# Edge features' products of a gated graph layer, split over two row groups of 64 partitions

## The chip, the cores and the metric

The kernel runs on one core of a Trainium2 chip. The metric is the device time of one execution in microseconds (us); lower is better. TensorE multiplies a stationary operand of up to 128 rows by 128 columns with a moving operand and adds into PSUM, which has eight banks of 128 x 512 fp32. VectorE (DVE), ScalarE (ACT), GpSimd (POOL) and SyncE (SP) are the other engines; each runs its own stream of instructions, and semaphores order them.

## The reference

Two graph layers on 2500 nodes of 256 features and 80000 edges sorted by destination. The first is relational; the second is gated, and the change lies in it:

```python
ei = jnp.concatenate([x[src], edge_attr], axis=-1)      # 256 + 64 features per edge
core = jnp.maximum(ei @ W1 + b1, 0.0) @ W2 + b2
gate = jax.nn.sigmoid(ei @ Wg + bg)
msg = gate * core
agg = jax.ops.segment_sum(msg, dst, num_segments=x.shape[0])
out = layernorm(agg + x) * gamma + beta
```

`edge_attr` has 64 features, so its share of `ei @ W1` (the pre-activation) and of `ei @ Wg` (the gate) is a product over 64 terms.

## The kernel before, in words

**Layer 0** walks over 125 groups of 640 edges. For each, POOL gathers rows of x, DVE builds weighted one-hot matrices, and TensorE sums into windows of 32 nodes (line 709). Between them, for each of 20 node tiles of 125 rows, TensorE mixes the sums (lines 669 to 681). `mix_x` begins such a tile with a matmul of one row: `ones_f[0:1]` against the bias row (line 669, fp32, which the hardware runs as two passes), between the matmuls of 128 rows of lines 709 and 671. At the end of a tile, `table` (line 699) forms x1 @ [W1 | Wg] and writes it to a table in HBM with 512 columns per node.

**Layer 1** walks over 313 chunks of 256 edges (two tiles of 128; the last chunk has one tile). POOL gathers 512 numbers per edge from the table into `rows`. The stream of each engine is written out as ticks, one chunk per tick, ten ticks to a period. In a tick TensorE runs, in this order:

1. `turn_rows` (line 825): four fp32 transposes of 128 x 128, which add the gathered pre-activation rows, turned, to what the previous tick's edge products left in PSUM bank 0 or 1.
2. `edge_products` of the next chunk (lines 804 to 815): eight matmuls, described below.
3. `second_product` of the previous chunk (lines 839 to 841): twelve matmuls with 256 moving columns, relu(pre) @ W2 in three fp32r terms.

Once in ten ticks it also runs `sums` (line 780), the one-hot product that adds 20 tiles of messages by node. Its stationary operand has 32 columns, and four such products go to the four column groups of the array. A few transposes (lines 790, 769) carry the sums on.

For the edge features, DMA loads the 64 feature rows of a group twice, into partitions 0 to 63 and 64 to 127 of `edge_f` (line 366). ACT rounds all 128 partitions to `edge_r` (line 534). DVE then overwrites the lower 64 partitions with the low part (line 1117, the function `split_lo`, two halves per group). The weights `we` hold W1's and Wg's edge rows twice in the same way, and `we_hi` and `we_lo` are their high and low parts on all 128 partitions. So one matmul over 128 rows with `we_hi` gives (high + low) x high, and one with `we_lo` gives (high + low) x low: two matmuls, four terms. Per chunk that is four matmuls with 256 moving columns of edges for the pre-activation (line 808, two halves of the output features by two weight parts, into bank 0 or 1) and four with 256 moving columns of weights for the gate (lines 813 and 814, two tiles of edges by two weight parts, into bank 2 or 3).

**Order.** A tick's edge products wait for `edge_split` (DVE's low part of a new group) and for `lo_ready` and `pre_ready` of two chunks ago, which free the banks. Their last matmul raises `z_ready`. DVE waits for it before it adds the gate's gathered rows (line 1204), ACT before it overwrites `edge_r` (line 533). PE's waits stand in its own stream, so everything behind them in the tick waits too. In DVE's and ACT's streams each step of a chunk stands in a fixed place of the tick as well: the gate (1204, then the sigmoid at 596), the relu (587), the low part of the hidden layer (1211), the message (1195).

Of the kernel before, what the change touches and what calls it, by code (L numbers as in the profile page):

```python
# [5 lines left out]
F32 = mybir.dt.float32  # L6
F32R = mybir.dt.float32r
# [5 lines left out]
P = 128  # L13
# [13 lines left out]
def build(nc, x, xT, src, dst, etype, edge_T, basis, comp, loop_w, bias0,  # L27
          W1, b1, W2, b2, Wg, bg, gamma, beta, out):
    N, D = x.shape
    G = src.shape[0]  # L30
    TILES = G * GROUP
    DE = edge_T.shape[0]
    NB, NR = basis.shape[0], comp.shape[0]
    C = D // P
# [11 lines left out]
    GE = GROUP * P  # L46
# [5 lines left out]
    with ctx:  # L52
        def sb(name, shape, dt=F32):
            return ctx.enter_context(nc.sbuf_tensor(name, shape, dt))
# [4 lines left out]
        bank = [ctx.enter_context(nc.psum_tensor(f"bank{i}", [P, 512], F32)) for i in range(8)]  # L59
# [27 lines left out]
        we_hi = sb("we_hi", [P, 2 * D], F32R)  # L87
        we_lo = sb("we_lo", [P, 2 * D], F32R)
# [41 lines left out]
            x1T = sb0("x1T", [P, C, NODE_TILE])  # L130
        edge_f = sb("edge_f", [P, 2, GE])
        edge_r = sb("edge_r", [P, 2, GE], F32R)
        h_hi = sb("h_hi", [P, 2, C, 2 * P], F32R)
        h_lo = sb("h_lo", [P, 2, C, 2 * P], F32R)
        msg = sb("msg", [P, QUAD * GROUP, D])
# [56 lines left out]
        def static(v):  # L192
            return isinstance(v, int)
# [83 lines left out]
        def chunk_at(k, i, lag):  # L277

            at = k - lag  # L280
            if static(i) and not 0 <= PER * i + at < CHUNKS:
                return None
            return PER * i + at, at % PER, i + at // PER
# [4 lines left out]
        def group_at(k, i, lag, tile):  # L288

            at = chunk_at(k, i, lag)
            for four in range(QUAD):
                if at and at[1] == chunk_of(four * GROUP + tile):
                    g = QUAD * at[2] + four
                    return None if static(g) and g >= G else (g, four, at[2])
            return None
# [11 lines left out]
        def width_of(u):  # L308
            return TILES - WIDE * u if static(u) and u == CHUNKS - 1 else WIDE
# [5 lines left out]
        def edge_slots(ten):  # L315

            return ten * WIDE % (2 * GROUP)
# [329 lines left out]
        def _(pe):  # L647
# [124 lines left out]
            def layer1(windows):  # L772
# [21 lines left out]
                def edge_products(k, i, lag):  # L794

                    u, ten, _ = chunk_at(k, i, lag)
                    width = width_of(u)
                    if at := group_at(k, i, lag, 0):
                        pe.wait_ge(edge_split, 2 * (at[0] + 1))
                    if not (static(u) and u < 2):  # L800
                        pe.wait_ge(lo_ready, u - 1)
                        pe.wait_ge(pre_ready, u - 1)
                    at = edge_slots(ten)
                    pair = edge_r[:, :, :].rearrange("p q e -> p (q e)")
                    edges = pair[:, at * P:(at + width) * P]
                    for c in range(C):
                        for part in (we_hi, we_lo):
                            pe.matmul(bank[ten % 2][:, c * 2 * P:(c * 2 + width) * P], part[:, c * P:(c + 1) * P], edges,  # L808
                                      start=(c == 0 and part is we_hi), stop=False, skip_group_check=True)
                    for j in range(width):  # L810
                        lhs = pair[:, (at + j) * P:(at + j + 1) * P]
                        to = bank[2 + ten % 2][:, j * D:(j + 1) * D]
                        pe.matmul(to, lhs, we_hi[:, D:2 * D], start=True, stop=False)  # L813
                        last = pe.matmul(to, lhs, we_lo[:, D:2 * D], start=False, stop=True)  # L814
                    last.then_inc(z_ready, 1)

                def turn_rows(u, ten, it):
# [27 lines left out]
                def tick(k, i, beat):  # L845
                    if at := chunk_at(k, i, 0):
                        turn_rows(*at)
                    if chunk_at(k, i, -1):
                        edge_products(k, i, -1)
# [31 lines left out]
                for b in range(2):  # L881
                    pe.matmul(bank[4 + b][:, :], we_hi[:, 0:P], we_hi[:, :]).then_inc(core_open, 1)
                edge_products(0, 0, 0)
                ticks(pe, tick)
                if windows == 1:
# [12 lines left out]
        def _(dve):  # L898
# [214 lines left out]
            def split_lo(g, q, half):  # L1113

                dve.wait_ge(edge_hi, g + 1)
                at = slice(half * GE // 2, (half + 1) * GE // 2)
                dve.tensor_tensor(edge_r[DE:P, q, at], edge_f[DE:P, q, at], edge_r[DE:P, q, at].bitcast(F32),  # L1117
                                  ALU.subtract).then_inc(edge_split, 1)

# [43 lines left out]

            def layer1(windows):
                split_lo(0, 0, 0)
                split_lo(0, 0, 1)
                split_lo(1, 1, 0)
                split_lo(1, 1, 1)
                dve.wait_ge(sum1_begun, NT)  # L1170
# [152 lines left out]
```

## Time and profile before

| | |
|---|---|
| median of 3 runs | 1816.0 us (1815.3 to 1816.29) |
| the profiled execution | 1821.94 us, its span 1820.0 us |
| PE busy | 1538.6 us, 85% of the span, 12004 matmuls |
| PEld busy | 1421.2 us, 78% |
| DVE, POOL, ACT busy | 1153.8, 1221.9, 757.0 us |
| granted TensorE clock, mean | 0.91 of full speed |

PE is TensorE's matmuls and PEld its loads of the stationary operand, which may run beside a matmul. The ends of matmuls are modelled by the profiler, and neighbouring matmuls overlap in the records, because one fills the array while the one ahead of it still drains. So what one matmul adds is the distance from its end to the end of the one ahead, not its recorded duration. A record's end is its start plus its duration.

### The profile page before, as it was taken

What the parts mean: (1) busy time and instruction counts of PE and PEld (TensorE: products, weight loads), DVE (VectorE), ACT (ScalarE), POOL (GpSimd) and SP (SyncE); (2) the same over time, 40 slices, a digit from 0 to 9 for tenths busy, and PEclk for the clock granted to TensorE, in tenths of its full rate; (3) what the DMA queues carried; (4) which work ended last, traced back from release to release, by engine and by line L of the source; (5) the groups of instructions that cost most, each with busy time, mean ns of one, the idle gap of its engine ahead of it and who ended that gap; (6) DMA issues with size and microseconds to landing.
All of it is one profiled execution on the core that took longest, in us unless ns stands there. A gap on an engine that the chain in (4) does not pass through costs nothing.

```text
span 1820.0 us, 38028 instructions
## 1 busy us (share of the span) xinstructions
PE 1538.6 (85%) x12004; PEld 1421.2 (78%) x12004; DVE 1153.8 (63%) x2503; ACT 757.0 (42%) x1307; POOL 1221.9 (67%) x1257
## 2 busy tenths in 40 slices
PE   4777677667767766877999999999999999999996
PEld 4666566566666655665999999999999999999995
DVE  5444344434434343343878787878888888888885
ACT  3000000000000000003666666667778777777775
POOL 7777777777777777773766666666666666666661
PEclk8688789888868888887999999999999999999998
DMA  5344344344434433444887777777777777777771
GB/s 165 102 116 116 111 116 117 109 114 120 116 112 116 116 112 113 117 118 135 251 228 219 221 221 223 219 222 221 226 224 224 222 223 217 216 220 222 217 222 56
DMA packets 155531, 307.35 MB, mean 169 GB/s; under 512 B 66257, under 2 KB 76702, under 8 KB 155458
## 3 DMA queue, kind: packets, MB, share of 16 engines
q0 software_dynamic: 80000, 245.84, 46.8%
q1 hardware_dynamic: 59032, 44.85, 9.7%
q10 hardware_dynamic: 16426, 15.82, 3.0%
q8 instruction: 30, 0.49, 0.1%
q14 instruction: 43, 0.35, 0.1%
HBM read 296.15 MB, written 10.24 MB: 168 GB/s over the span
## 4 chain that ended last, share of the span: by engine, by line
PE 53%; POOL 33%; issue 12%; DMA 1%; POOLq 0%; DVE 0%; ACT 0%; SPq 0%; DVEq 0%; ACTq 0%
POOL x_rows L406 33%; PE bank L808 8%; PE bank L839 8%; PE bank L841 8%; PE bank L840 8%; PE bank L825 8%; PE bank L780 4%; PE bank L813 4%; PE bank L814 4%; POOL rows L421 1%; PE bank L790 0%; DMA rows<-node_table,src_slot 0%; PE bank L709 0%; DMA node_table<-table_s 0%; PE bank L699 0%
## 5 line engine op out<-in xcount | busy, mean ns | idle before, releaser
L421 POOL DMA_INDIRECT rows<-node_table,src_slot x625 | 599.2, 959 | 367.8 <-issue 155.4
L406 POOL DMA_INDIRECT x_rows<-in_x,src_slot x625 | 619.7, 992 | 193.6 <-issue 189.9
L709 PE MATMUL bank<-whot,x_rows 128*128 128x128 f32 x2500 | 414.8, 339 | 245.2 <-DMA x_rows<-in_x,src_slot 230.1
L709 PEld LDWEIGHTS bank<-whot,x_rows 128*128 128x128 f32 x2500 | 394.0, 249 | 283.6 <-issue 178.3
L839 PE MATMUL bank<-w_hi,h_hi 128*128 128x256 f32 x1250 | 348.5, 279 | 1.4 <-ACT bank L601 1.4
L841 PE MATMUL bank<-w_hi,h_lo 128*128 128x256 f32 x1250 | 346.9, 278 | 0.0
L840 PE MATMUL bank<-w_lo,h_hi 128*128 128x256 f32 x1250 | 346.6, 277 | 0.0
L587 ACT ACTIVATE h_hi<-bank 128x512 fp32r<-128x512 f32 x313 | 186.3, 595 | 217.8 <-PE bank L825 217.6
L1007 DVE TENSOR_TENSOR sumT<-sumT,bank 128x256 f32 x125 | 52.8, 422 | 348.0 <-PE bank L709 331.4
L1195 DVE TENSOR_TENSOR msg<-rows,bank 128x512 f32<-128x512 f32 x313 | 212.3, 678 | 60.1 <-PE bank L780 54.3
L1211 DVE SCALAR_TENSOR_TENSOR h_lo<-bank,h_hi 128x512 fp32r<-128x512 f32 x313 | 214.6, 686 | 40.2 <-ACT h_hi L587 37.9
L839 PEld LDWEIGHTS bank<-w_hi,h_hi 128*128 128x128 f32 x1250 | 234.7, 188 | 1.8 <-issue 1.6
L841 PEld LDWEIGHTS bank<-w_hi,h_lo 128*128 128x128 f32 x1250 | 234.8, 188 | 0.0
L840 PEld LDWEIGHTS bank<-w_lo,h_hi 128*128 128x128 f32 x1250 | 234.3, 187 | 0.0
L1204 DVE TENSOR_TENSOR rows<-bank,rows 128x512 f32<-128x512 f32 x313 | 215.4, 688 | 14.4 <-DMA rows<-node_table,src_slot 8.6
L596 ACT ACTIVATE rows<-rows 128x512 f32<-128x512 f32 x313 | 196.4, 627 | 37.9 <-DVE rows L1204 37.5
L825 PE MATMUL bank<-ident,rows 128*128 128x128 f32 x1250 | 190.6, 275 | 5.8 <-DMA rows<-node_table,src_slot 5.7
L808 PE MATMUL bank<-edge_r,we_hi 128*128 128x256 f32 x626 | 190.8, 325 | 3.2 <-DVE edge_r L1117 3.2
L601 ACT ACTIVATE bank<-b_bc 128x512 f32<-128x512 f32 x313 | 186.6, 596 | 0.0
L808 PE MATMUL bank<-edge_r,we_lo 128*128 128x256 f32 x626 | 162.3, 282 | 0.0
L813 PE MATMUL bank<-we_hi,edge_r 128*128 128x256 f32 x625 | 159.5, 279 | 0.0
L814 PE MATMUL bank<-we_lo,edge_r 128*128 128x256 f32 x625 | 159.1, 278 | 0.0
(99 smaller groups left out, 1866.3 us busy)
## 6 DMA issues: line engine op xcount, KB each, us to landing
edge_f<-in_edge_T SPq DMA_DIRECT2D x250, 160.0 KB
x_rows<-in_x,src_slot POOLq DMA_INDIRECT x625, 2.8
rows<-node_table,src_slot POOLq DMA_INDIRECT x625, 4.0
node_table<-table_s ACTq DMA_DIRECT2D x20, 250.0 KB
src_slot<-in_src SPq DMA_DIRECT2D x250, 2.5 KB, 2.9
xT_s<-in_xT ACTq DMA_DIRECT2D x20, 125.0 KB, 2.8
x_beta_rows<-xb_s ACTq DMA_DIRECT2D x20, 125.0 KB
f_xb<-x_beta_rows SPq DMA_DIRECT2D x20, 125.0 KB
```

Of the source, the lines that this page charges most:

```text
L406: pool.indirect_dma_start(out=x_rows[:, q * GROUP + j, :], out_offset=None, in_=x, in_offset=bass.IndirectOffsetOnAxis(ap=src_slot[:, q, j ...
L421: pool.indirect_dma_start(out=rows[:, at, :], out_offset=None, in_=h_table, in_offset=bass.IndirectOffsetOnAxis(ap=src_slot[:, four, j:j + ...
L709: last = pe.matmul(bank[5 + slot][:, c * NB * WIN:(c + 1) * NB * WIN], x_rows[:, q * GROUP + j, c * P:(c + 1) * P], whot[:, slot, j, :, :] ...
L808: pe.matmul(bank[ten % 2][:, c * 2 * P:(c * 2 + width) * P], part[:, c * P:(c + 1) * P], edges, start=(c == 0 and part is we_hi), stop=Fal ...
L813: pe.matmul(to, lhs, we_hi[:, D:2 * D], start=True, stop=False)
L814: last = pe.matmul(to, lhs, we_lo[:, D:2 * D], start=False, stop=True)
L825: last = pe.matmul(bank[ten % 2][:, to:to + P], rows[:, at + j, c * P:(c + 1) * P], ident[:, :], is_transpose=True, start=False, stop=(j = ...
L839: pe.matmul(to, hi, w2_hi[:, c, :], start=False, stop=False, skip_group_check=True)
L840: pe.matmul(to, hi, w2_lo[:, c, :], start=False, stop=False, skip_group_check=True)
L841: last = pe.matmul(to, lo, w2_hi[:, c, :], start=False, stop=(c == C - 1), skip_group_check=True)
L1204: dve.tensor_tensor(gates, by_edge(2, u, ten), gates, ALU.add).then_inc(pre_ready, 1)
L1211: dve.scalar_tensor_tensor(out=h_lo[:, half, :, 0:wide], in0=pre_turned(u, ten), scalar=0.0, in1=h_hi[:, half, :, 0:wide].bitcast(F32), op ...
```

## The change

`edge_products` no longer multiplies over 128 rows. Each matmul takes 64: the pre-activation's run on partitions 0 to 63, the gate's on partitions 64 to 127, and they alternate. To have the high and the low part of the edges on all partitions, DVE writes the low part to a new tile `edge_l` on 128 partitions rather than over the lower half of `edge_r`. Each product has three terms now (high x high, low x high, high x low; low x low is left out), so a chunk has twelve matmuls, six in each row group. The banks are as before: 0 or 1 for the pre-activation, 2 or 3 for the gate. The waits ahead of the block and the semaphore behind it stay.

```diff
+        edge_l = sb("edge_l", [P, 2, GE], F32R)
...
-                    pair = edge_r[:, :, :].rearrange("p q e -> p (q e)")
-                    edges = pair[:, at * P:(at + width) * P]
-                    for c in range(C):
-                        for part in (we_hi, we_lo):
-                            pe.matmul(bank[ten % 2][:, c * 2 * P:(c * 2 + width) * P], part[:, c * P:(c + 1) * P], edges,
-                                      start=(c == 0 and part is we_hi), stop=False, skip_group_check=True)
-                    for j in range(width):
-                        lhs = pair[:, (at + j) * P:(at + j + 1) * P]
-                        to = bank[2 + ten % 2][:, j * D:(j + 1) * D]
-                        pe.matmul(to, lhs, we_hi[:, D:2 * D], start=True, stop=False)
-                        last = pe.matmul(to, lhs, we_lo[:, D:2 * D], start=False, stop=True)
+                    his = edge_r[:, :, :].rearrange("p q e -> p (q e)")
+                    los = edge_l[:, :, :].rearrange("p q e -> p (q e)")
+                    terms = ((his, we_hi), (los, we_hi), (his, we_lo))
+                    upper, lower = slice(0, DE), slice(DE, P)
+                    for half in range(C):
+                        for t, (part, weights) in enumerate(terms):
+                            last = pe.matmul(bank[ten % 2][:, half * 2 * P:(half * 2 + width) * P],
+                                             weights[upper, half * P:(half + 1) * P],
+                                             part[upper, at * P:(at + width) * P],
+                                             start=(half == 0 and t == 0), stop=False, skip_group_check=True)
+                            if half < width:
+                                last = pe.matmul(bank[2 + ten % 2][:, half * D:(half + 1) * D],
+                                                 part[lower, (at + half) * P:(at + half + 1) * P],
+                                                 weights[lower, D:2 * D], start=(t == 0), stop=(t == 2))
...
-                dve.tensor_tensor(edge_r[DE:P, q, at], edge_f[DE:P, q, at], edge_r[DE:P, q, at].bitcast(F32),
+                dve.tensor_tensor(edge_l[:, q, at], edge_f[:, q, at], edge_r[:, q, at].bitcast(F32),
                                   ALU.subtract).then_inc(edge_split, 1)
```

## Rows read from the trace of the kernel before

**Rows 1.** The page: PE's and DVE's load in tenths, 40 slices of 45.5 us.
```profile
PE   4777677667767766877999999999999999999996
DVE  5444344434434343343878787878888888888885
```
**Rows 2.** Busy time of the engines in two stretches of layer 1, granted clock, DMA share.
```profile
core 0: us, PE busy (x) PEld busy (x) DVE busy (x) ACT busy (x) POOL busy (x), PEclk, DMA share, GB/s
...
1000.00:1400.00 400.00, 400.00 (x3733) 383.64 (x3735) 330.25 (x647) 280.33 (x492) 253.00 (x264) 1.00 0.78 222
1400.00:1790.00 390.00, 390.00 (x3636) 374.25 (x3626) 336.46 (x690) 306.18 (x525) 241.04 (x252) 1.00 0.77 217
```
**Rows 3.** Chain of work by time, 1000 to 1790 us: two periods of ten ticks.
```profile
1035.10 2.30 PE bank L780 x40
...
1065.34 2.30 PE bank L780 x40
```
**Rows 4.** PE in order of time, one tick: start us, length us, instruction, count.
```profile
1302.13 0.60 PE L825 MATMUL bank<-ident,rows 128*128 128x128 f32 x4
1302.49 0.37 PE L808 MATMUL bank<-edge_r,we_hi 128*128 128x256 f32 x1
1302.69 0.28 PE L808 MATMUL bank<-edge_r,we_lo 128*128 128x256 f32 x1
1302.82 0.28 PE L808 MATMUL bank<-edge_r,we_hi 128*128 128x256 f32 x1
...
1303.28 0.28 PE L813 MATMUL bank<-we_hi,edge_r 128*128 128x256 f32 x1
1303.39 0.28 PE L814 MATMUL bank<-we_lo,edge_r 128*128 128x256 f32 x1
1303.50 0.28 PE L839 MATMUL bank<-w_hi,h_hi 128*128 128x256 f32 x1
...
1304.75 0.28 PE L841 MATMUL bank<-w_hi,h_lo 128*128 128x256 f32 x1
```
**Rows 5.** PE in order of time around the one-row matmul of layer 0.
```profile
730.72 1.13 PE L709 MATMUL bank<-whot,x_rows 128*128 128x128 f32 x7
731.78 0.69 PE L669 MATMUL bank<-bias_row,ones_f 1*125 1x256 f32 x2
732.40 0.70 PE L671 MATMUL bank<-ident,xT_s 128*125 128x128 f32 x4
732.94 1.03 PE L674 MATMUL bank<-loop_sb,xT_s 128*125 128x256 f32 x4
```
**Rows 6.** The weight loads (PEld) of the same place.
```profile
731.78 0.29 PEld L669 LDWEIGHTS bank<-bias_row,ones_f 1*125 1x125 f32 x2
732.40 0.51 PEld L671 LDWEIGHTS bank<-ident,xT_s 128*125 128x125 f32 x4 [0.33 <-issue]
```
**Rows 7.** Line 669 alone between 731.0 and 733.0 us: durations in ns, min/median/max.
```profile
L669 PEld LDWEIGHTS bank<-bias_row,ones_f x2: 179/181/183, 731.8 to 731.9; 1*125 1x125 f32 x2
```
**Rows 8.** PE in order of time around the four column groups' sums.
```profile
1307.69 0.28 PE L841 MATMUL bank<-w_hi,h_lo 128*128 128x256 f32 x1
1307.89 2.37 PE L780 MATMUL bank<-msg,hot 128*32 128x256 f32 x40
1310.19 0.66 PE L825 MATMUL bank<-ident,rows 128*128 128x128 f32 x4
```
**Rows 9.** Groups of instructions by line and shape, 1000 to 1800 us: busy us, mean ns.
```profile
L841 PEld LDWEIGHTS bank<-w_hi,h_lo 128*128 128x128 f32 x1052 | 197.6, 188 | 0.0
...
L1204 DVE TENSOR_TENSOR rows<-bank,rows 128x512 f32<-128x512 f32 x262 | 180.6, 689 | 3.9 <-issue 0.3
...
L1117 DVE TENSOR_TENSOR edge_r<-edge_f,edge_r 64x320 fp32r<-64x320 f32 x206 | 92.3, 488 | 3.2
...
L1204 DVE TENSOR_TENSOR rows<-bank,rows 128x256 f32<-128x256 f32 x1 | 0.4, 425 | 0.0
```

## The prediction

> **What bounds the kernel now.** I read the page's slices first. In the first 19 PE's load is 4 to 8 tenths; from there to the end PE stands at 9 of 9, and DVE at 7 to 8 [rows 1]. That second part is layer 1, the only part that the change touches. The busy times by stretch say it exactly: of 400 us PE is busy for 400.00, of 390 for 390.00, at a granted clock of 1.00, the 2.4 GHz level, while DVE has 330 and 336, ACT 280 and 306, POOL 253 and 241 [rows 2]. The chain of work then shows how steady this is: the sums of two neighbouring periods start at 1035.10 and 1065.34, so ten ticks take 30.24 us, 3.02 us each [rows 3]. Layer 1 is 313 ticks of TensorE work without a hole, and a nanosecond added to or taken from a tick's PE work is worth 313 ns, until another engine becomes the bound.
>
> In order of time one tick shows the block that changes. The four transposes end at 1302.13 + 0.60 = 1302.73, the last edge product (L814) at 1303.39 + 0.28 = 1303.67, and the first matmul of the second product at 1303.50 + 0.28 = 1303.78 [rows 4]. So the eight edge products take 0.94 us, 117 ns each, and from the transposes' end to the first second product it is 1.05 us. The twelve matmuls of the second product follow at (1304.75 - 1303.50) / 11 = 114 ns. A matmul of 256 fp32r columns thus costs 114 to 117 ns, with the load of its weights hidden beside it, although one load is recorded with 188 ns [rows 9]. The modelled durations (280 ns) overlap and are no cost.
>
> **The change, part by part.**
>
> *Slots.* Eight matmuls over 128 rows go, twelve over 64 rows come. If the two row groups work side by side, twelve are six slots. The trace has no row groups side by side; it has column groups. The sums issue 40 passes in 2.37 us, start to end [rows 8]; a single such pass takes 0.217 us, since L674's four end at 732.94 + 1.03 = 733.97 and L671 ahead of them at 732.40 + 0.70 = 733.10 [rows 5], so 40 in a row would take over 8 us. Four at a time is what 2.37 us shows: ten rounds of 0.217. I therefore take full concurrency: six slots of 115 ns, between the two spacings above, 690 ns, plus 7 ns for the second of a pair. Bounds: six at 114 ns if all is well, twelve at 114 ns if nothing overlaps.
>
> *Entering and leaving 64-row operation.* The block now stands between matmuls of 128 rows: transposes ahead of it, the second product behind. What does such a change of the array's shape cost? Two places show one. At the one-row matmul, L709 ends at 730.72 + 1.13 = 731.85, the two passes of L669 at 731.78 + 0.69 = 732.47, the four of L671 at 732.40 + 0.70 = 733.10 [rows 5]. Two passes of 256 columns should add 2 x 0.217 = 0.43; they add 0.62, so entering costs 0.19 us. Four transposes of 128 columns should add half as much each, 4 x 0.109 = 0.44; they add 0.63, so leaving costs 0.19 us. The weight loads tell why. The first load of L671 begins at 732.40 after 0.33 us in which PEld was idle [rows 6], though nothing but the matmul ahead of it was under way: a load does not go ahead over a change of shape, so it is exposed, and a pause of some 0.1 us stands ahead of it. The second load of L669 begins 0.29 - 0.18 = 0.11 us after the first [rows 6, 7], which is what one full load takes, and it runs beside its own matmul. So 0.19 us is about 0.09 of pause and 0.10 of load. The other place is the sums, with loads of 32 columns. L841 ends at 1307.97, L780 at 1310.26: 2.29 us for 2.17 us of rounds, 0.12 to enter. L825 ends at 1310.85: 0.59 us for 0.44, so 0.15 to leave [rows 8]. That is the lower bound for a switch, 0.27 us for the pair; the upper one is two of L669's switches, 0.38 us. I take 0.38 us, since the edge products load 128 columns, which L669's 125 resemble and the sums' 32 don't. Both switches come in every tick.
>
> One rule bears on whether 64 rows are such a change at all. The Trainium skill, page TensorEngine Tiling (Array Packing), section Key Properties, says that a change of tiling mode, not merely of tile, drains TensorE, and it lists 64-row tiles as a mode of their own. The rows show it for one row and for 32 columns; no row here shows it for 64 rows. The same page's table of theoretical speedups gives up to 2x for 64 rows, which by itself would be the second rival below.
>
> *The sum on PE.* Before: 0.94 us. After: 0.38 + 0.69 + 0.01 = 1.08 us. A tick gets 0.14 us longer. Nothing on PE hides it, since PE has no idle time [rows 2]. Times 313: +44 us. With the sums' switches instead (0.27 us) it is +0.03 us a tick, +9 us; with L669's switches and slots of 0.13 us (the start distance from L808's second matmul to its third, 1302.69 to 1302.82 [rows 4]) it is 0.38 + 0.78 - 0.94 = 0.22, +69 us.
>
> *DVE.* `split_lo` now writes 128 partitions instead of 64, the same 320 elements each. L1204 takes 689 ns for 512 elements and 425 for 256, so 1.03 ns an element, and 320 elements should take 425 + 66 = 491; the 64-partition form takes 488 [rows 9]. Partitions cost nothing, so this is zero. If it did cost, say 50 ns on 250 instructions, 12 us of DVE work would fall on an engine with 54 us free in the second stretch [rows 2]. The separate tile removes no wait, as the waits are the same.
>
> *Order.* `z_ready` comes at the end of the block as before, 0.14 us later in its tick; DVE's gate, ACT's sigmoid and the message follow it, but the whole tick is longer by the same amount, and what they feed (the banks, two ticks on) keeps its distance. POOL's gathers and the DMA have 0.36 and 0.22 of their time free [rows 2] and gain some. Layer 0 stays. The five matmuls more or less in the last narrow chunk are nothing.
>
> Against the profiled execution: 1821.9 + 44 = 1866 us. It lies 5.9 us above the median of the runs, so the median becomes 1816 + 44 = **1860 us**, between 1825 and 1885 by the bounds.
>
> **The rivals.**
>
> *The two groups' loads, or their matmuls, take turns.* Then the concurrency is lost and the switches stay. For it: each matmul brings a load of about 0.106 us [rows 6, 7] for a slot of 0.115, so one stream of loads can feed one matmul per slot and not two; twelve loads in turn take 1.27 us. The sums don't exclude it, as their loads are a quarter as wide. Against it: there four loads go in with one round, and no round is late. Price: 0.38 + 1.27 to 1.37 (twelve at 114) - 0.94 = 0.71 to 0.81 us a tick, 2038 to 2070 us. The Trainium skill, page TensorE: Matmul & The Clock Gate, Part 3, says that a load overlaps a matmul in flight only when their row groups differ. By that rule, each group's next load would wait for that group's matmul and land in this same region. The second load of L669 speaks against it [rows 6]: it runs while the first pass is on the same row.
>
> *No switch cost for groups of 64 (the other side).* The place is the two borders of the block; it decides the sign at (0.94 - 0.70) / 2 = 0.12 us a switch, at the cheapest that the rows show (0.12 to 0.19). If both are free, a tick loses 0.24 us, 75 us in all: 1741 us. DVE would then be busy for 336 / 390 x 3.02 = 2.61 of 2.78 us a tick, still under the bound, so little of the gain would be lost: 1741 to 1760.
>
> *One border is cheap.* If only one of the two exposes a load, for instance because the load of 64 rows may go ahead of the last transposes, the block costs 0.19 + 0.70 = 0.89, and the time is about 1800 to 1816 us: no change or a small gain. For it: nothing in the rows, where both borders cost in both places.
>
> **How the numbers follow.** Forecast (switches cost as in the rows, the groups overlap) 0.72; taking turns 0.11; both borders free 0.06; one border cheap 0.06; something between forecast and taking turns (loads in turn for some pairs, or slots of 150 ns, up to 1950) 0.05. The forecast's own range is 1825 to 1885. I widen the range to 1816 to 1900, which takes in a little of the one-border case and most of the one in between; outside are taking turns, free borders, and the rest of these two, about 0.2. A measurement of this kernel can tell 0.2% (3.6 us) from no change. Faster: 0.06 + 0.04 = 0.10; within 0.2%: 0.03; slower: 0.87.
>
> **What would show it.** In the tick of the changed kernel: a pause of PEld ahead of the first 64-row load and ahead of the first load of the second product; the end of the transposes to the end of the first of the second product 1.05 us before, 1.19 after; upper and lower matmuls starting in pairs a few ns apart, pairs at 0.114 to 0.12 us; ten ticks 31.6 us in place of 30.24; DVE's subtraction still at 0.49 us; PE still at full load and clock 1.00. Singles at 0.11 us in place of pairs would mean that they take turns; no pause at the borders, that the second rival holds; a PE with idle time in layer 1, that another engine has become the bound and my sum no longer applies.

## The result and the profile after

The changed kernel takes 1874.5 us (median of 4 runs, 1870.1 to 1876.1) against 1816.1 us before. The ratio is 1.032, with a 95% interval of 1.031 to 1.034: slower by 58 us. The forecast was 1860 us, slower by 44.

The page shows the same picture as before: PE at 9 tenths or more through layer 1. This is PE's and DVE's load in tenths, in 40 slices of 46.9 us, to be held against [rows 1].

```profile
PE   4677677687767766759999999999999999999996
...
DVE  5444344344444443436777777777878888887875
```

By stretch, with the columns of [rows 2], PE is still busy for every microsecond, at a granted clock of 1.00, and DVE, ACT and POOL have more idle time than before. PE's busy time can't show the borders of the block, since the recorded duration of the first matmul behind a border (0.38 or 0.39 us) covers the pause; the ends of the records, below, show them.

```profile
1000.00:1400.00 400.00, 400.00 (x4016) 346.68 (x4016) 306.66 (x603) 255.31 (x459) 237.81 (x249) 1.00 0.75 209
1400.00:1790.00 390.00, 390.00 (x3907) 338.84 (x3904) 315.21 (x651) 283.38 (x495) 229.51 (x242) 1.00 0.75 208
```

No engine has taken PE's place as the bound. A tick of PE's stream takes longer. The chain of work gives the length of ten ticks, 1074.08 - 1041.91 = 32.17 us, in place of 30.24 [rows 3]:

```profile
1041.91 2.29 PE bank L781 x40
...
1074.08 2.30 PE bank L781 x40
```

The tick itself, PE in order of time (start us, length us, instruction, count), beside [rows 4]:

```profile
1301.89 0.66 PE L829 MATMUL bank<-ident,rows 128*128 128x128 f32 x4
1302.48 0.38 PE L811 MATMUL bank<-edge_r,we_hi 64*128 64x256 f32 x1
1302.48 0.39 PE L816 MATMUL bank<-we_hi,edge_r 64*128 64x256 f32 x1
1302.70 0.28 PE L811 MATMUL bank<-edge_l,we_hi 64*128 64x256 f32 x1
1302.71 0.28 PE L816 MATMUL bank<-we_hi,edge_l 64*128 64x256 f32 x1
...
1303.17 0.27 PE L811 MATMUL bank<-edge_r,we_lo 64*128 64x256 f32 x1
1303.18 0.28 PE L816 MATMUL bank<-we_lo,edge_r 64*128 64x256 f32 x1
1303.39 0.39 PE L843 MATMUL bank<-w_hi,h_hi 128*128 128x256 f32 x1
```

and its weight loads, PEld:

```profile
1302.48 0.18 PEld L811 LDWEIGHTS bank<-edge_r,we_hi 64*128 64x128 f32 x1 [0.17 <-issue]
1302.48 0.18 PEld L816 LDWEIGHTS bank<-we_hi,edge_r 64*128 64x128 f32 x1
1302.59 0.19 PEld L811 LDWEIGHTS bank<-edge_l,we_hi 64*128 64x128 f32 x1
1302.59 0.19 PEld L816 LDWEIGHTS bank<-we_hi,edge_l 64*128 64x128 f32 x1
```

Upper and lower matmul start within 0.01 us of each other, so each pair fills one slot. Their two loads start together too and go in beside each other. At both borders the ends lie far apart. The transposes end at 1302.55 and the first pair at 1302.87, where one matmul in a running stream adds 0.12. The last pair ends at 1303.46 and the second product's first matmul at 1303.78. Ahead of the first 64-row load, PEld stood idle for 0.17 us.

The same four distances, from the ends of the records for every tick with twelve matmuls in its second product from 1000 us on (some 262 ticks of each kernel), as means in ns:

| | before | after | difference |
|---|---|---|---|
| end of transposes to end of the first edge product | 125 | 312 | +187 |
| from there to the end of the last edge product | 811 | 593 | -218 |
| from there to the end of the second product's first | 121 | 318 | +197 |
| from there to the end of its twelfth | 1267 | 1291 | +24 |
| sum | | | +190 |

190 ns times 313 ticks are 59 us; 58 were measured. The later comparisons use these distances too.

### The profile page after: what moved, and what is told of

It reads as the page before. It is cut to its first block, busy times and chain, and to the rows that moved or that the text cites. A ratio compares the mean times of both kernels' runs of the same rounds, so it can differ in the third digit from the quotient of the medians.

```text
span 1874.3 us, 40530 instructions
## 1 busy us (share of the span) xinstructions
PE 1604.5 (86%) x13255; PEld 1393.2 (74%) x13255; DVE 1148.1 (61%) x2503; ACT 744.0 (40%) x1307; POOL 1216.2 (65%) x1257
## 4 chain that ended last, share of the span: by engine, by line
PE 55%; POOL 32%; issue 11%; DMA 1%; POOLq 0%; DVE 0%; ACT 0%; SPq 0%; DVEq 0%; ACTq 0%
POOL x_rows L407 31%; PE bank L811 13%; PE bank L843 11%; PE bank L845 8%; PE bank L844 8%; PE bank L829 8%; PE bank L781 4%; PE bank L816 2%; PE bank L791 0%; PE bank L710 0%; DMA x_rows<-in_x,src_slot 0%; DMA node_table<-table_s 0%; DMA src_slot<-in_src 0%; PE bank L770 0%; PE bank L700 0%
## 5 line engine op out<-in xcount | busy, mean ns | idle before, releaser
L710 PE MATMUL bank<-whot,x_rows 128*128 128x128 f32 x2500 | 419.5, 341 | 233.7 <-DMA x_rows<-in_x,src_slot 223.3
L710 PEld LDWEIGHTS bank<-whot,x_rows 128*128 128x128 f32 x2500 | 398.5, 251 | 271.9 <-issue 185.9
L843 PE MATMUL bank<-w_hi,h_hi 128*128 128x256 f32 x1250 | 382.9, 306 | 1.4 <-ACT bank L602 1.4
L811 PE MATMUL bank<-edge_r,we_hi 64*128 64x256 f32 x626 | 206.5, 330 | 1.0 <-DVE edge_l L1121 1.0
L816 PE MATMUL bank<-we_hi,edge_r 64*128 64x256 f32 x625 | 207.1, 331 | 0.0
L602 ACT ACTIVATE bank<-b_bc 128x512 f32<-128x512 f32 x313 | 185.9, 594 | 0.0
L811 PE MATMUL bank<-edge_l,we_hi 64*128 64x256 f32 x626 | 173.3, 277 | 0.0
L816 PE MATMUL bank<-we_lo,edge_r 64*128 64x256 f32 x625 | 173.2, 277 | 0.0
```

What stands on the lines that cost most here:

```text
L710: last = pe.matmul(bank[5 + slot][:, c * NB * WIN:(c + 1) * NB * WIN], x_rows[:, q * GROUP + j, c * P:(c + 1) * P], whot[:, slot, j, :, :] ...
L811: last = pe.matmul(bank[ten % 2][:, half * 2 * P:(half * 2 + width) * P], weights[upper, half * P:(half + 1) * P], part[upper, at * P:(at ...
L816: last = pe.matmul(bank[2 + ten % 2][:, half * D:(half + 1) * D], part[lower, (at + half) * P:(at + half + 1) * P], weights[lower, D:2 * D ...
L843: pe.matmul(to, hi, w2_hi[:, c, :], start=False, stop=False, skip_group_check=True)
```

## The experiments

Theory A says that each change between 128-row and 64-row work stops PE's pipeline for some 0.19 us. Theory B says that the pairs, or twelve loads in place of eight, are what costs. Theory C puts part of the loss on DVE. Times of runs are medians; the kernel before took 1817 to 1818 us beside them.

### Eight products on 64 rows, no pairs

```diff
-                    edges = pair[:, at * P:(at + width) * P]
+                    edges = pair[0:DE, at * P:(at + width) * P]
...
-                        lhs = pair[:, (at + j) * P:(at + j + 1) * P]
+                        lhs = pair[0:DE, (at + j) * P:(at + j + 1) * P]
```
(the weights' rows are cut to `0:DE` in the same way, in the kernel before)

> The kernel before, with its eight edge products per chunk on 64 rows instead of 128 (partitions 0 to 63 alone, so the low part of the edges is left out). Same number of matmuls, same columns, no pairs, no new tile. Theory A (the cost is two changes of row mode per tick, 0.19 us to enter and 0.20 to leave): 0.385 us x 313 = +120 us, 1936 us, up to 1945 if the second product runs at 118 ns a matmul as in the changed kernel. Theory B (the cost lies in the pairs, or in twelve loads instead of eight): no pairs and eight loads here, so 1816 to 1825 us.

Measured: 1945.2 us, ratio 1.071 (1.069 to 1.073), +128 us. The block's own length did not change: 806 ns from the first to the last product, 811 before. The two borders are 311 and 314 ns. This separates the theories. With no pair, no added matmul and no new tile, the whole price of the borders appears, and theory B falls. The second product runs slower here as well, 1296 ns for its eleven steps against 1267; that is 9 of the 128 us.

### One product on 64 rows

```diff
-                        last = pe.matmul(to, lhs, we_lo[:, D:2 * D], start=False, stop=True)
+                        few = slice(0, DE if j == width - 1 else P)
+                        last = pe.matmul(to, lhs[few, :], we_lo[few, D:2 * D], start=False, stop=True)
```

> The kernel before with one of its eight edge products, the last of the gate, on 64 rows instead of 128 (the low x low product of one tile of edges is left out). One entry and one exit per tick around a single matmul. Theory A (a border has a fixed price, whatever lies between): 0.385 us x 313 = +120 us, 1936 us, and up to 1945. If the price goes with the number of 64-row matmuls: an eighth of what eight64 lost (128 us), 1832 us.

Measured: 1933.4 us, +116 us. PE in order of time, around that one matmul:

```profile
1302.74 0.28 PE L813 MATMUL bank<-we_hi,edge_r 128*128 128x256 f32 x1
1302.94 0.38 PE L815 MATMUL bank<-we_lo,edge_r 64*128 64x256 f32 x1
1303.26 0.38 PE L840 MATMUL bank<-w_hi,h_hi 128*128 128x256 f32 x1
1303.48 0.28 PE L841 MATMUL bank<-w_lo,h_hi 128*128 128x256 f32 x1
```

The ends are at 1303.02, 1303.32 and 1303.64: 0.30 and 0.32 apart, where 0.114 is the rule. A single 64-row matmul among 128-row ones costs nearly as much as eight do (the 12 us between the two are mostly the second product, whose eleven steps take 1258 ns here in the mean and 1296 there). The price belongs to the border and does not grow with what lies between.

### Four borders in place of two

```diff
-                    for half in range(C):
+                    for half in halves:
...
                     for j in range(width_of(u)):
+                        if j == 1 and between:
+                            between()
```
(`edge_products` is called with the first half ahead of the second product, and by `between` with the second half)

> The changed kernel with its block of twelve cut in two: three pairs ahead of the second product, three pairs between its two tiles. The same matmuls, four changes of row mode per tick instead of two. Theory A: another 0.385 us a tick, +120 us on the changed kernel, about 1995 us. Theory B: no more matmuls and loads than before, so about 1875 us.

Measured: 2001.3 us, ratio 1.102, +127 us on the changed kernel with the very same matmuls. Borders in and out are 311 to 318 ns, all four. Ten ticks take 36.20 us against 32.17, so 0.40 us a tick for two more borders.

### Six upper ones, then six lower ones

```diff
                     for half in range(C):
                         for t, (part, weights) in enumerate(terms):
                             last = pe.matmul(bank[ten % 2][:, half * 2 * P:(half * 2 + width) * P],
...
-                            if half < width:
-                                last = pe.matmul(bank[2 + ten % 2][:, half * D:(half + 1) * D],
...
+                    for half in range(width):
+                        for t, (part, weights) in enumerate(terms):
                             last = pe.matmul(bank[2 + ten % 2][:, half * D:(half + 1) * D],
```

> The changed kernel with the six upper products first and the six lower ones behind them, not alternating. Theory A (neighbours in different row groups run side by side, neighbours in the same one do not): the block goes from six slots to twelve, less one pair at the seam, so +5 to +6 x 0.115 us a tick, +180 to +216 us on the changed kernel, 2055 to 2090 us. If the pairs had not truly run side by side: about 1875 us.

Measured: 1979.5 us, ratio 1.090, +105 us on the changed kernel, little more than half of the 180 to 216 that were expected. PE in order of time:

```profile
1304.46 0.38 PE L811 MATMUL bank<-edge_r,we_hi 64*128 64x256 f32 x1
1304.69 0.28 PE L811 MATMUL bank<-edge_l,we_hi 64*128 64x256 f32 x1
1304.81 0.28 PE L811 MATMUL bank<-edge_r,we_lo 64*128 64x256 f32 x1
1304.82 0.39 PE L817 MATMUL bank<-we_hi,edge_r 64*128 64x256 f32 x1
1304.93 0.27 PE L811 MATMUL bank<-edge_r,we_hi 64*128 64x256 f32 x1
...
1305.15 0.27 PE L811 MATMUL bank<-edge_r,we_lo 64*128 64x256 f32 x1
1305.16 0.28 PE L817 MATMUL bank<-we_lo,edge_r 64*128 64x256 f32 x1
...
1305.52 0.28 PE L817 MATMUL bank<-we_lo,edge_r 64*128 64x256 f32 x1
```

Within one row group the matmuls do run one after another, 0.11 to 0.12 us apart. But the first lower one starts at 1304.82, beside the third upper one, though three upper ones stand ahead of it in the program. The block takes nine slots, not twelve: 934 ns from the first end to the last, against 593. That is +0.34 us a tick, 107 us. So two row groups do work at the same time, and by the records the first lower matmul starts ahead of three upper ones that stand before it in the program. The time bears that out without the records: in strict order only one pair could overlap, at the seam, and the block would take eleven slots.

### Two lower products instead of six

```diff
-                            if half < width:
+                            if half < width and t == 0:
                                 last = pe.matmul(bank[2 + ten % 2][:, half * D:(half + 1) * D],
```

> The changed kernel without the second and third term of the gate (the low x high and high x low products on the lower rows are left out): six upper matmuls and two lower ones per chunk, two borders. Theory A: the lower group's products lie beside the upper's and cost almost nothing, so 1865 to 1874 us. Theory B (twelve loads and matmuls are what costs): four of twelve gone, 0.06 us a tick or more, 1855 us or less.

Measured: 1878.3 us (2 runs), +4 us on the changed kernel instead of -9 to 0. The ratio to the kernel before is 1.033 (1.030 to 1.035), against 1.032 for the changed kernel, so the two can't be told apart. The block is 583 ns against 593, the second product 1296 against 1291. Four of the six lower products are gone and nothing is gained, so the lower group is free beside the upper one, to within the 10 ns of the block.

### DVE's half alone

```diff
+        edge_l = sb("edge_l", [P, 2, GE], F32R)
...
-                dve.tensor_tensor(edge_r[DE:P, q, at], edge_f[DE:P, q, at], edge_r[DE:P, q, at].bitcast(F32),
+                dve.tensor_tensor(edge_l[:, q, at], edge_f[:, q, at], edge_r[:, q, at].bitcast(F32),
```

> The kernel before with DVE's half of the change alone: the low part goes to the new tile on 128 partitions, and TensorE multiplies as before (with the lower half of edge_r holding the high part, so the low part of the edges is left out). Theory A: DVE's price goes by elements per partition, not by partitions, so 1816 us, within 3. Theory C (part of the loss is DVE's or the tile's): some of the 58 us, 1820 to 1874 us.

Measured: 1816.4 us, ratio 0.9995 (0.998 to 1.001). The subtraction's group, by line and shape (busy us, mean ns), shows 485 ns on 128 partitions where 64 took 488 [rows 9]:

```profile
L1118 DVE TENSOR_TENSOR edge_l<-edge_f,edge_r 128x320 fp32r<-128x320 f32 x206 | 91.2, 485 | 0.0
```

Theory C falls.

### The block behind the second product

```diff
-                    if chunk_at(k, i, -1):
-                        edge_products(k, i, -1)
                     if at := chunk_at(k, i, 1):
                         second_product(at[0], at[1])
+                    if chunk_at(k, i, -1):
+                        edge_products(k, i, -1)
```

> The changed kernel with TensorE's block moved behind the second product of its tick, so that it is left into the next tick's transposes and not into the second product. Theory A with its split (a pause of 0.09 us, and an exposed load that takes 0.107 us for the second product's 128 fp32r columns but 0.057 for a transpose's): leaving costs 0.05 us less a tick, -15 us on the changed kernel, about 1859 us. If the whole of a border is a pause that has nothing to do with the load behind it: 1874 us. Slower than 1874 us would mean that the later gate sum has put another wait on the path.

Measured: 1872.6 us, ratio 1.029 (1.027 to 1.031), where 1859 was expected. The border was sized rightly. From the last pair's end to the end of the first transpose it is 259 ns, against 109 in a running stream: 0.150 us to leave, where leaving into the second product costs 0.197. The same trace shows what makes the difference, since in some ticks other transposes stand behind the block. These are two such places, PE and PEld, with the last lower matmul ahead of each:

```profile
1329.24 0.27 PE L816 MATMUL bank<-we_lo,edge_r 64*128 64x256 f32 x1
1329.45 0.48 PE L770 MATMUL bank<-ident,f_sum 128*125 128x128 f32 x2
1329.45 0.29 PEld L770 LDWEIGHTS bank<-ident,f_sum 128*125 128x125 f32 x2
...
1341.28 0.28 PE L816 MATMUL bank<-we_lo,edge_r 64*128 64x256 f32 x1
1341.49 0.44 PE L791 MATMUL bank<-ident,sum_rows 128*128 128x128 f32 x2
1341.49 0.20 PEld L791 LDWEIGHTS bank<-ident,sum_rows 128*128 128x128 f32 x2
```

L791's second load starts 0.06 us after its first and L770's, with 125 columns, 0.11 us. Their first transposes end 258 and 304 ns behind the last pair (means of 26 and 19 ticks), so 0.149 and 0.195 us more than in a running stream: the border is dearer by the time that the load takes longer. And into the sums of line 781, with 32 columns, leaving costs no more from 64 rows than from 128 (333 ns either way, 27 ticks): there the two switches fall together.

In the first periods ten ticks take 31.57 us against 32.17. From the thirteenth period on, when the output's normalisation begins, they take 32.58 against 32.38, and the gain is given back. There PE stands still once in a period, in this case for 0.58 us until L602, ACT's seeding of the second product's bank with b2:

```profile
1500.67 0.65 PE L829 MATMUL bank<-ident,rows 128*128 128x128 f32 x4
1501.90 0.36 PE L843 MATMUL bank<-w_hi,h_hi 128*128 128x256 f32 x1 [0.58 <-ACT bank L602]
```

ACT in the same stretch:

```profile
1499.35 1.28 ACT L597 ACT_TABLE_LOAD   x1
1500.64 0.63 ACT L597 ACTIVATE rows<-rows 128x512 f32<-128x512 f32 x1
1501.18 0.58 ACT L602 ACTIVATE bank<-b_bc 128x512 f32<-128x512 f32 x1
```

The seeding follows the sigmoid, and the sigmoid follows a table load of 1.28 us that the normalisation's square root brings with it. By the ends, the second product's first matmul comes 0.94 us behind the transposes here, not 0.12. In the old order some 0.9 us of edge products lie between the two and cover this; in the new one nothing does.

### One block for two ticks, and its control

```diff
                     if at := chunk_at(k, i, 1):
                         second_product(at[0], at[1])
+                    if k % 2 == 0:
+                        for lag in (-1, -2):
+                            if chunk_at(k, i, lag):
+                                edge_products(k, i, lag)
```
(the call ahead of the second product goes; the control makes the same edit in the kernel before; below, tsee is the changed kernel in this order and tsee128 the control)

> The changed kernel with the blocks of two chunks together, behind the second product of every even tick: one entry and one exit for two ticks. Theory A: (0.19 + 0.15 + 12 x 0.115 + 0.01) / 2 = 0.865 us a tick for the block against 0.94 in the kernel before, so -23 us, 1793 us; with the second product at 118 instead of 115 ns a matmul about 1800 us. Theory B (cost in the pairs or loads): no change against the changed kernel, about 1874 us.

> The control of the one with the blocks of two chunks together: the kernel before, its eight 128-row products in the same places as there. No row mode changes at all, so by theory A nothing but the order is different: 1816 us, within 4. A gain here would mean that the order and not the halved number of borders helps.

Measured: 1825.4 us for the changed kernel in this order, ratio 1.004 (1.002 to 1.005), and 1850.9 us for the kernel before in this order, ratio 1.018 (1.016 to 1.020). Both are slower than I said, since the order itself costs 33 us. The control's distances account for it: per tick, the second product's first matmul ends 171 ns behind what stands ahead of it and not 121 (16 us), its eleven steps take 1294 ns and not 1267 (8 us), and once in two ticks some 65 ns pass at the seam between the two chunks' products (10 us). But the difference between the two is 25 us in favour of the row groups, and their distances explain it. Per two ticks the 64-row version pays 313 - 118 = 195 ns to enter and 259 - 109 = 150 to leave, and its block is shorter by 1816 - 1298 = 518 ns. That is 173 ns, and 156 times that is 27 us. Of the 518 some 65 are the wait at the seam, which the control has and the 64-row version does not. Without them 108 ns are left, 17 us. So the row groups win once a block holds enough work for its two borders, but more than a third of this win is a wait that went.

### Two attempts to mend the order

In tsee the second product is late in more than a third of the ticks: its first matmul ends 178 ns behind the transposes in the mean, 118 where nothing holds it up. First I took DVE's low part of the hidden layer for the cause and moved it ahead of the message:

```diff
-                    if at := chunk_at(k, i, 2):
-                        weigh_messages(*at)
                     if at := chunk_at(k, i, 0):
...
                                                  op1=ALU.subtract).then_inc(lo_ready, 1)
+                    if at := chunk_at(k, i, 2):
+                        weigh_messages(*at)
```

> The kernel with the blocks of two chunks together (label tsee), and in DVE's stream the low part of the hidden layer ahead of the message of two chunks ago. In tsee, three of the five ticks without a block have the second product stand still for about 0.17 us behind the transposes, since the low part comes 1.9 us after its transposes and only 1.8 us of other work lie between. Theory A: that wait goes, 3 x 0.17 us per ten ticks, 0.052 us a tick, -16 us: about 1809 us, below the kernel before. If the wait has another cause, 1825 us as tsee.

> The control of tsee_lo_first: the kernel before, 128-row products in their old place, with DVE's two steps exchanged in the same way. PE has no idle time there, so an earlier low part can bring nothing: 1816 us, within 4.

Measured: 1965.5 us (ratio 1.082) and 1847.8 us (ratio 1.017). Both expectations missed, and in a way that points to the cause. This is who waited for whom in tsee_lo_first between 1000 and 1780 us (total us, times, longest us):

```profile
ACT bank L602 <- DVE msg L1201: 158.0, 206, 0.8
...
PE bank L843 <- ACT bank L602: 74.7, 89, 1.1
```

A later message makes ACT's seeding late, and the second product waits for the seeding. In tsee itself, PE in order of time in a late tick:

```profile
1120.00 0.60 PE L829 MATMUL bank<-ident,rows 128*128 128x128 f32 x4
1120.53 0.35 PE L843 MATMUL bank<-w_hi,h_hi 128*128 128x256 f32 x1
```

and DVE's low part and ACT's seeding ahead of it:

```profile
1119.41 0.69 DVE L1217 SCALAR_TENSOR_TENSOR h_lo<-bank,h_hi 128x512 fp32r<-128x512 f32 x1 [0.37 <-ACT h_hi L588]
```
```profile
1119.79 0.59 ACT L602 ACTIVATE bank<-b_bc 128x512 f32<-128x512 f32 x1
```

The low part ends at 1120.10, the seeding at 1120.38, and the second product starts at 1120.53. So the seeding has to come earlier. It was put ahead of the sigmoid:

```diff
-                        act.wait_ge(pre_ready, u + 1)
-                        gates = rows[:, row_slots(u, ten)[1], D:2 * D]
-                        act.activation(gates, gates, ACT.Sigmoid).then_inc(gate_ready, 1)
...
                             [P, width_of(u), D]), ACT.Copy).then_inc(core_seeded, 1)
+                        act.wait_ge(pre_ready, u + 1)
+                        gates = rows[:, row_slots(u, ten)[1], D:2 * D]
+                        act.activation(gates, gates, ACT.Sigmoid).then_inc(gate_ready, 1)
```

> The kernel with the blocks of two chunks together (label tsee), and in ACT's stream the seeding of PSUM with b2 ahead of the sigmoid of the same chunk. In tsee the second product stands still for 0.17 us in three of ten ticks; there the low part of the hidden layer had ended 0.4 us before, but the seeding only 0.15 us before, so the wait is for the seeding. Theory A: it comes 0.5 us earlier, the wait goes, 3 x 0.17 us per ten ticks, -16 us on tsee: about 1809 us, below the kernel before. If the message that the seeding itself waits for comes late, or the sigmoid's delay puts a new wait on DVE's message: 1825 us or more.

Measured: 1812.2 us, ratio 0.9979 (0.9968 to 0.9991), where 1809 was expected. The second product's first matmul now ends 119 ns behind the transposes in the mean, so that wait is gone. Part of it comes back within the block, whose length rises from 1298 to 1343 ns: in 47 of 129 blocks some 0.11 us pass ahead of its second half. This version beats both kernels, though the one before by only 4 us, 0.2%. What 128-row products would take with the same order and the same seeding was not run. From tsee128's distances it can be estimated at 1835 us: 1851 less the 16 us by which its second product comes late.

## Why the prediction was right, and where its sum was short

**The bound.** PE stayed full at clock 1.00, and nanoseconds per tick turned into time times 313, as said.

**The borders.** Forecast 0.38 us for the two, from the one-row matmul [rows 5]; measured 0.384, and 64 rows behave as one row did. Its split into a pause and an exposed load was argued then. The part of the load is now borne out by three exits: 0.149 to 0.150 us into transposes whose loads follow each other by 0.06 us, 0.195 into transposes of 125 columns, whose loads come 0.11 apart, and 0.197 into the second product, whose loads of 128 fp32r columns come 0.11 apart as well (1303.39 to 1303.50 in the changed kernel). The difference of 0.05 is the same each time. What the remaining 0.09 us of pause consists of, no run shows. The Trainium skill, page TensorEngine Tiling (Array Packing), section Key Properties, states that changing the tiling mode drains TensorE. The trace agrees for 64 rows, with 0.19 us at each border of the changed kernel; it shows the pause, not what happens in the array meanwhile.

**The slots.** The pairs run side by side, and the rival in which they take turns (2038 to 2070 us) did not come. The Trainium skill, page TensorE: Matmul & The Clock Gate, Part 3, says that a weight load overlaps a matmul in flight only if their row groups differ. The trace does not agree: the second upper load starts at 1302.59, while the first upper matmul is still on the same rows, and pairs 0.12 us apart leave no room for loads of 0.11 us and matmuls in turn.

**DVE.** Zero as forecast, shown by the run of its half alone.

**The size.** 0.19 us a tick was measured where the sum said 0.14. The borders were exact to 0.004, so the miss of 14 us lies in two other terms. First, the block within its borders: it shrank by 0.218, not by 0.94 - 0.70 = 0.24. Behind the first pair the sum has 5 x 115 + 7 = 582 ns, and 593 were measured: the upper matmuls do come 115 ns apart, but the lower one of the last pair ends 17 ns behind the upper one, not 7. Behind the first old product the sum has 7 x 117.5 = 822 ns, and 811 were measured in the mean; the sum took its 0.94 from one tick. Second, a term that I had taken at nothing: the second product, whose matmuls are unchanged. Before, its eleven steps take 1249 ns in 156 of 262 ticks and some 1296 in the others, 1267 in the mean; after the change nine ticks in ten are of the slower kind, 1291 in the mean. That is 0.024 us a tick, 8 us.

**Left open** is why a stream of fp32r matmuls runs at 113.5 ns a step in some ticks and 118 in others. It is not the border alone: one64 has the borders and mostly the fast steps (1249), and tsee128 has no border and the slow ones (1296). Nor is it chance: it goes by the tick's place in the period. With place 0 for the first tick behind the sums, the ticks at even places are fast before the change and those at 3, 5 and 7 slow, with hardly an exception in the 26 periods from 1000 us on; after it, only the tick at place 3 is fast, in every period. No run was made for it alone.

**The other side.** The rival with cheap borders had its turning point at 0.12 us a border. The cheapest border that stands by itself is 0.150; only an exit into the sums, which is a switch anyway, added nothing.

## What to carry to other kernels

Two row groups take two products of 64 rows in one slot, but going into them and out again costs a fixed 0.35 to 0.39 us here, as much as three to three and a half slots of 256 columns, whether one matmul or twelve pairs lie between. Count the slots saved per visit first: this change saves two (eight to six) and so loses; two chunks per visit save four, and against the same order they win 25 us, of which some 17 are the slots. And when work is moved on a full engine, ask what it had covered: here the old place of the block hid ACT's seeding, and moving it gave back most of what the cheaper border had won.

## What was not expected of the hardware

- With all upper products ahead of all lower ones in the program, the first lower one still started beside the third upper one, three instructions early by the records, and twelve products took nine slots by the time.
- A visit's price hardly depended on its length: +116 us for one 64-row matmul a tick, +128 for eight.
- What a border costs depends on the load behind it: 0.15 us into transposes of 128 columns, 0.195 into those of 125.
- Steps of the same fp32r matmul at 113.5 or 118 ns, constant over a whole tick and changing between ticks by their place in the period, at a granted clock of 1.00.
